# Row groups of heads and summed maxima in the attention layers, and a head-mixing layer on VectorE

## The diff under test

The queries and keys of layers 0 and 2 are written by DMA to stacks in DRAM during the projection, each head with its own rows: one row for the maximum (zero for queries, one for keys), three times the head's columns, and zeros up to 32 or 64 rows. A unit loads QA and KA from there; the masked copies of the keys are gone, and layer 0 projects 64 key columns instead of 256. A product takes its head's rows alone, at the row position of that head. DVE reduces two 512-column banks in one instruction. ACT copies the negated transposed maxima from PSUM to QM, and POOL adds QM to QA. The exponential takes one bank at a time, with three banks for ST. The loops are written out. In layer 3, DVE does the rotation, all products with v, and the sums; q, k, v and their products lie so that the innermost run of a product is contiguous, and the division by the softmax sum comes after the sum over v.

```diff
+def start_phase(core, next_raw, next_bias, stacks, fill):
...
+                e.wait_ge(filled, 2)
+                for Qs, Ks, hd, blank, stacked in stacks:
+                    for n, to in enumerate((Qs, Ks)):
+                        to = to.rearrange("b n r s -> (b n) r s")
+                        units, used = to.shape[0], 1 + 3 * hd
+                        e.dma_start(to[:, 0, :], fill[0:units, n, :]).then_inc(blank[2 * n], 16)
+                        e.dma_start(to[:, used:, :], fill[0:units, 0:1, :].broadcast_to([units, to.shape[1] - used, S])
+                                    ).then_inc(blank[2 * n + 1], 16)
...
+                if stack is not None:
+                    Qs, Ks, hd, blank, stacked = stack
+                    for n, piece in enumerate(blank):
+                        e.wait_ge(piece, 16)
+                    for n, (b, (dst, half, m)) in enumerate((b, x) for b in range(B) for x in tiles):
+                        e.wait_ge(fm_lo, n + 1)
+                        to, parts = (Qs, (0, 0, 1)) if dst is q else (Ks, (0, 1, 0))
+                        rows = rows_of(dst)
+                        heads = rows // hd
+                        for j, part in enumerate(parts):
+                            e.dma_start(to[b, heads * half:heads * (half + 1), 1 + hd * j:1 + hd * (j + 1), :],
+                                        dst[part][0:rows, at_of(dst, b, half), :].bitcast(F32)).then_inc(stacked[b], 16)
...
+def attention_phase(core, tag, stacks, stacked, V, O, heads, hd, o_at, residual_bias, next_raw, blank=()):
...
+    NU = B * 8
+    NM = 2 * G
...
+    plan = []
+    for u in range(-2, NU + 1):
+        ahead = [("max", u + 1, i) for i in range(NM // 2, NM)] + [("max", u + 2, 0), ("turn", u, 0)] + \
+            [("max", u + 2, i) for i in range(1, NM // 2)]
+        plan += [x for x in ahead if x[0] == "turn" or 0 <= x[1] < NU]
+    number = {item: n for n, item in enumerate(plan)}
...
-        SM = ph.ps("SM", [P, RING, S])
-        ST = ph.ps("ST", [P, 4, S])
+        SM = ph.ps("SM", [P, 2, 2, S])
+        ST = ph.ps("ST", [P, 3, S])
         PV = ph.ps("PV", [P, S])
...
+        def pe_max(e, u, i):
             if not live(u):
                 return
+            if i == 0:
+                e.wait_ge(q_in[u % 4], 16 * (u // 4 + 1))
+                e.wait_ge(k_in[u % 4], 16 * (G if shared else 1) * (u // 4 + 1))
+            qt, g0 = divmod(2 * i, G)
+            out = claim(e, ("max", u, i))
+            for n, g in enumerate((g0, g0 + 1)):
+                rows = slice(R * g, R * g + KU)
+                e.matmul(out[:, n, :], QA[rows, u % 4, qt * P:(qt + 1) * P], KA[rows, u % 4, :],
+                         start=True, stop=True, tile_position=(R * g, 0)).then_inc(sm_ready, 1)
+        def dve_max(e, u, i):
             if not live(u):
                 return
+            qt, g0 = divmod(2 * i, G)
+            if i == 0:
                 need(e, mt_ready, u - 1)
+            e.wait_ge(sm_ready, 2 * (u * NM + i + 1))
+            to = MX[:, u % 2, qt, :].rearrange("p (g r) -> p g r", g=G)[:, g0:g0 + 2, 0]
+            e.tensor_reduce(to, SM[:, number["max", u, i] % 2], AXX, ALU.max).then_inc(mx_done, 1)
+        def pe_turn(e, u):
+            out = claim(e, ("turn", u, 0))
+            if live(u + 1):
+                e.wait_ge(mx_done, (u + 2) * NM)
+                for qt in range(4):
+                    mm = e.transpose(out[:, 0, qt * P:(qt + 1) * P], MX[:, (u + 1) % 2, qt, :], core.ident[:])
+                mm.then_inc(mt_ready, 1)
+            if live(u - 1):
+                e.wait_ge(ot_done, u)
+                for qt in range(4):
+                    mm = e.transpose(out[:, 1, qt * P:(qt + 1) * P], OT[:, (u - 1) % 2, qt * P:(qt + 1) * P], core.ident[:])
+                mm.then_inc(to_ready, 1)
...
+        def part(a, s):
+            return (a, s) if G == 4 else (a % 2, 2 * s + a // 2)
+        def pe_scores(e, u, s, a):
             if not live(u):
                 return
+            if s == 0 and a == 0:
+                e.wait_ge(m_done, u + 1)
+            n = u * n_st + 4 * s + a
+            need(e, exp_done, n - 2)
+            g, kt = part(a, s)
+            rows = slice(R * g, R * g + KU)
+            e.matmul(ST[:, n % 3, :], KA[rows, u % 4, kt * P:(kt + 1) * P], QA[rows, u % 4, :],
+                     start=True, stop=True, tile_position=(R * g, 0)).then_inc(st_ready, 1)
+        def act_exp(e, u, s, a):
+            n = u * n_st + 4 * s + a
+            e.wait_ge(st_ready, n + 1)
+            if a == 0:
+                need(e, pv_step, u * NS + s - 1)
+            e.activation(PT[:, s % 2, a, :], ST[:, n % 3, :], ACT.Exp).then_inc(exp_done, 1)
...
+                    need(e, st_ready, (u - 3) * n_st)
+                    e.dma_start(QA[:, u % 4, :].bitcast(F32), Qs[b, G * h:G * h + G].rearrange("g r s -> (g r) s")
+                                ).then_inc(q_in[u % 4], 16)
+                    if shared:
+                        for g in range(G):
+                            e.dma_start(KA[R * g:R * g + R, u % 4, :].bitcast(F32), Ks[b, h]).then_inc(k_in[u % 4], 16)
+                    else:
+                        e.dma_start(KA[:, u % 4, :].bitcast(F32), Ks[b, G * h:G * h + G].rearrange("g r s -> (g r) s")
+                                    ).then_inc(k_in[u % 4], 16)
+                for piece in blank:
...
+                for u in range(NU):
+                    e.wait_ge(qm_done, u + 1)
+                    e.tensor_tensor(QA[:, u % 4, :], QA[:, u % 4, :].bitcast(F32), QM[:, u % 2, :],
+                                    ALU.add).then_inc(m_done, 1)
+                    values(u + 3)
...
+                for u in range(-1, NU + 1):
                     for s in range(NS):
+                        for a in range(4):
+                            if live(u):
+                                act_exp(e, u, s, a)
+                            if (s, a) == ((3, 0) if G == 4 else (1, 3)) and live(u + 1):
+                                e.wait_ge(mt_ready, u + 2)
+                                need(e, m_done, u)
+                                e.activation(QM[:, (u + 1) % 2, :], SM[:, number["turn", u, 0] % 2, 0, :], ACT.Copy,
+                                             scale=-1.0).then_inc(qm_done, 1)
+                            if (s, a) == (1, 0) and u >= 1:
+                                e.wait_ge(pv_step, u * NS)
+                                need(e, to_ready, u - 2)
+                                e.activation(OT[:, (u - 1) % 2, :], PV[:], ACT.Copy).then_inc(ot_done, 1)
...
+                for u in range(-2, NU + 1):
+                    if G == 4:
+                        between = [[4], [5], [6], [7], [8], ["turn"], [9], [10, 11]]
+                    else:
+                        between = [[2], [3], [4], ["turn", 5]]
+                    for s in range(NS):
+                        for half in range(2):
+                            for a in (2 * half, 2 * half + 1):
+                                pe_scores(e, u, s, a)
+                            for x in between[2 * s + half]:
+                                if x == "turn":
+                                    pe_turn(e, u)
+                                else:
+                                    pe_max(e, u + 1 + x // NM, x % NM)
+                        pe_pv(e, u if s else u - 1, s - 1 if s else NS - 1)
...
-        NB = 6
+        NB = 4
-        RO = ph.sb("RO", [P, 3, 2 * D])
+        RO = ph.sb("RO", [P, 2, 2 * D])
-        AVP = ph.sb("AVP", [P, 2, H * HD * H])
+        AVP = ph.sb("AVP", [P, H * HD * H])
+        AVS = ph.sb("AVS", [P, H, HD])
+        rc = ph.sb("rc", [P, 2, H])
...
-                        x = qk_ps[:, s, :].rearrange("p (g c r) -> p c g r", c=8, r=2)
+                        x = qk_ps[:, s, :].rearrange("p (g h c r) -> p c r g h", g=2, c=8, r=2)
-                            r = RT[:, s, f, :].rearrange("p (g c r) -> p c g r", c=8, r=2)
+                            r = RT[:, s, f, :].rearrange("p (g c r h) -> p c r g h", g=2, c=8, r=2)
...
-                for i in range(NT + 4):
-                        e.tensor_tensor(r[:, 0], tc[:, 0], ts[:, 1], ALU.subtract)
-                        e.tensor_tensor(r[:, 1], ts[:, 0], tc[:, 1], ALU.add).then_inc(ro_done, 1)
-                        av_product(e, t, 0, pool_heads(t)).then_inc(av_done, 1)
...
+                def rotate(t):
+                    e.wait_ge(rt_done, t + 1)
+                    need(e, prd_done, t - 1)
+                    tc = RT[:, t % 2, 0, :].rearrange("p (g r h) -> p r g h", r=2, h=H)
+                    ts = RT[:, t % 2, 1, :].rearrange("p (g r h) -> p r g h", r=2, h=H)
+                    r = RO[:, t % 2].rearrange("p (g r h) -> p r g h", r=2, h=H)
+                    e.tensor_tensor(r[:, 0], tc[:, 0], ts[:, 1], ALU.subtract)
+                    e.tensor_tensor(r[:, 1], ts[:, 0], tc[:, 1], ALU.add).then_inc(ro_done, 1)
+                def qk_products(t):
```

(172 more changed lines are left out.)

299 lines of the change are left out of this document (51 added, 248 removed).

## The program it belongs to

```python
# layer 0: 32 query heads of 8 columns, 8 key and value heads shared by 4 query heads each
sim = jnp.einsum('bghnc,bhsc->bghns', q, k)            # (4, 4, 8, 512, 512)
o = jnp.einsum('bghns,bhsc->bghnc', jax.nn.softmax(sim, axis=-1), v)
# layer 2: 16 heads of 16 columns, 64 (batch, head) pairs
attn = jax.nn.softmax(jnp.einsum('gqd,gkd->gqk', q, k) * norm, axis=-1)
ctx = jnp.einsum('gqk,gkd->gqd', attn, v)
# layer 3: q and k rotated; every token attends over its own 16 heads
qk = jnp.einsum('bshd,bstd->bsht', q, k) / jnp.sqrt(jnp.float32(D))
out = jnp.einsum('bsht,bstd->bshd', jax.nn.softmax(qk, axis=-1), v)
```

## The kernel as it stood

| What | us |
|---|---|
| Median of three runs (lowest to highest) | 2283.64 (2282.48 to 2285.09) |
| The profiled execution, and its span in the trace | 2285.52, and 2284.3 |
| Busy over the span: PE, DVE, ACT, POOL | 1879.9, 1671.7, 868.0, 793.9 |
| Start and layer 0 projection, 0 to 69 us: PE, DVE, ACT busy | 41.1, 23.5, 16.3 |
| Layer 0 attention, 69 to 485 us: PE, DVE, ACT, POOL busy | 416.0, 371.5, 256.5, 138.0 |
| Layer 2 attention, 1350 to 1400 us: PE, DVE, ACT, POOL busy | 48.9, 46.7, 30.6, 16.7 |
| Layer 3 head mixing, 1850 to 1900 us: PE, DVE, ACT, POOL busy | 30.5, 49.8, 7.9, 40.1 |

### One profiled run, no edit

One profiled execution on the slowest core, in us unless ns is written; L12 is line 12 of the kernel. 1 busy time (PEld: TensorE's weight loads), 2 busy tenths in 40 slices (PEclk: granted clock), 3 DMA queues, 4 the chain that ended last, 5 costly groups with the idle time before them and its releaser, 6 DMA issues. The chain is left out here.

```text
span 2284.3 us, 30486 instructions
## 1 busy us (share of the span) xinstructions
PE 1879.9 (82%) x9294; PEld 1282.7 (56%) x9294; DVE 1671.7 (73%) x2860; ACT 868.0 (38%) x1593; POOL 793.9 (35%) x808
## 2 busy tenths in 40 slices
PE   7899999996979899899916899989988555307898
PEld 5455555554867766566505455557856444307786
DVE  3788888866656636666454899974469999986676
ACT  2366666654523322233212466653332121003321
POOL 0532323313121232100081433340258878755101
PEclk9799999997989989999958899999988776757899
DMA  2111111110000181212120222210000000011000
GB/s 91 42 29 34 28 28 34 28 56 17 1 8 1 43 351 51 76 61 61 47 69 10 63 54 52 54 40 17 1 6 3 5 14 17 5 23 65 5 15 19
DMA packets 86711, 92.70 MB, mean 41 GB/s; under 512 B 44865, under 2 KB 66881, under 8 KB 84674
## 3 DMA queue, kind: packets, MB, share of 16 engines
q1 hardware_dynamic: 82210, 78.44, 12.0%
q0 software_dynamic: 4384, 12.78, 1.7%
HBM read 45.22 MB, written 20.81 MB: 29 GB/s over the span
## 5 line engine op out<-in xcount | busy, mean ns | idle before, releaser
L527 DVE TENSOR_REDUCE l0a_MX_s<-l0a_SM 128x1 f32<-128x512 f32 x512 | 334.6, 688 | 45.1 <-PE l0a_SM L515 41.9
L566 ACT ACTIVATE l0a_PT<-l0a_ST 128x1024 f32<-128x1024 f32 x256 | 248.3, 1021 | 168.6 <-PE l0a_ST L555 168.6
L1691 POOL TENSOR_TENSOR l3a_AVP_s<-l3a_SC_s,l3a_VV_s 128x3840 f32<-128x3840 f32 (+1 forms) x16 | 217.9, 13622 | 73.0 <-DVE l3a_OO_s L1834 73.0
L678 POOL TENSOR_TENSOR l0a_KA_s<-l0a_KR,l0a_mask_s 128x512 fp32r<-128x512 f32 x128 | 129.1, 1039 | 313.3 <-DMA l0a_KR<-l_k_hi_s 302.8
L1739 PE MATMUL l3a_sc<-l3a_PRD_s,ident 128*128 128x256 f32 x512 | 138.4, 437 | 114.9 <-DVE l3a_PRD_s L1799 114.9
L515 PE MATMUL l0a_SM<-l0a_KA_s,l0a_QA 96*128 96x512 f32 x512 | 201.6, 440 | 11.0 <-POOL l0a_KA_s L678 11.0
L1739 PEld LDWEIGHTS l3a_sc<-l3a_PRD_s,ident 128*128 128x128 f32 x512 | 113.2, 224 | 137.0 <-DVE l3a_PRD_s L1799 117.9
L527 DVE TENSOR_REDUCE l2a_MX_s<-l2a_SM 128x1 f32<-128x512 f32 x256 | 166.9, 687 | 12.5 <-PE l2a_SM L515 7.4
L515 PEld LDWEIGHTS l0a_SM<-l0a_KA_s,l0a_QA 96*128 96x128 f32 x512 | 96.3, 193 | 138.7 <-DVE l0a_MX_s L527 89.0
L566 ACT ACTIVATE l2a_PT<-l2a_ST 128x1024 f32<-128x1024 f32 x128 | 127.4, 1022 | 95.2 <-PE l2a_ST L555 95.2
L555 PE MATMUL l0a_ST<-l0a_QA,l0a_KA_s 128*128 128x512 f32 x512 | 161.1, 397 | 0.0
(11 more groups left out here) (474 smaller groups left out, 4666.5 us busy)
## 6 DMA issues: line engine op xcount, KB each, us to landing
l1e_wall_s<-l_w SPq DMA_DIRECT2D x8, 1536.0 KB, 18.5
l_gathered<-l1e_zero_s SPq DMA_DIRECT2D x1, 4992.0 KB, 18.9
l1e_Xg_s<-l_gathered SPq DMA_DIRECT2D x39, 128.0 KB, 2.2
l_results<-l1e_Yb_s SPq DMA_DIRECT2D x39, 128.0 KB, 1.7
l0a_QA<-l_q_hi_s SPq DMA_DIRECT2D x64, 64.0 KB, 2.0
l0a_KR<-l_k_hi_s SPq DMA_DIRECT2D x64, 64.0 KB, 2.0
l2a_QA<-l2x_q_hi_s SPq DMA_DIRECT2D x64, 64.0 KB, 2.0
l2a_KR<-l2x_k_hi_s SPq DMA_DIRECT2D x64, 64.0 KB, 2.0
```

The costliest lines, as they stand in the source:

```text
L527: e.tensor_reduce(MX[:, r % 2, qt, g:g + 1], SM[:, slot("max", cu, 4 * c + i), :], AXX, ALU.max).then_inc(mx_done, 1)
L566: e.activation(PT[:, s % 2, 2 * half:2 * half + 2, :], ST[:, 2 * half:2 * half + 2, :], ACT.Exp).then_inc(exp_done, 1)
L678: e.tensor_tensor(KA[:, r, g, :], KR[:, r % 2, :], mask[:, g:g + 1].broadcast_to([P, S]), ALU.mult).then_inc(ka_ready, 1)
L1691: return e.tensor_tensor(out, a, v, ALU.mult)
```

## Expected

The prediction took ACT to become the bound in layer 0's attention. From 2284 us it took 48 (layer 0) and 80 (layer 3) and added 10 (stacks): about 2166, stated as 2170 us, between 2105 and 2240 eight times in ten.

## On the chip

The edit cost 4.5% of the run time.

The changed kernel takes 2388.60 us (median of four, 2373.32 to 2396.72) against 2284.06 us (median of four): the ratio is 1.045, interval 1.0398 to 1.0503. It is slower. The profiled execution is the shortest of the four; its mean granted clock of PE is 0.822 of full speed, and the longer ones have 0.813, 0.811 and 0.808.

A forecast was written before the change was run, and what follows sets the result against it.

The forecast's parts named there:

- ACT becomes the bound in layer 0, 11.5 us a unit, 48 us less: Layer 0 attention: ACT at 10.8 us, with waits 11.5 instead of 13.0 a unit, 32 units, 48 us less.
- the strongest way to the other side: Layer 0 attention: products on 25 or 49 rows get PE's lower clock, 17 us a unit, about 2330 us; slower: 0.10.
- More work would fill PE's gaps and bring the clock back: Layer 0, rival for the repeated product: more work fills PE's gaps, clock above 0.9, about 2290 us; no chance given.
- Layer 2 gains nothing, 7.5 us a unit: Layer 2 attention: negated copy and 1.04 us POOL addition leave ACT idle; about 7.5 us a unit against 7.3.
- The stacks add 10 us: Ahead of the first units of layers 0 and 2: added DMA writes, 10 us in all after the shorter projection.
- Layer 3 gives 80 us: Layer 3 loop: DVE alone, without POOL holding it up, takes 16.5 instead of 23.5 us a middle tile; 80 us less.

## Review

### Why the prediction was wrong

The main cause: PE was granted its lower clock, 1.2 GHz, through most of layer 0's attention, because the change lets its products of queries with keys fill 25 of the array's 128 rows instead of 96 and 128. The stage went from 431.1 to 557.1 us, its clock from 0.98 to 0.65. With the maxima's products put on all 128 rows, and nothing else touched, the clock was 1.00 in the middle of the stage (0.96 over it), the stage took 480.2 us, and the kernel 2298.00 us instead of 2388.60. With the same products, also one after the other, on 25 rows (layer 2: 49) the clock was 0.50, the stage took 662.4 us and the kernel 2587.38 us.

- *ACT becomes the bound in layer 0, 11.5 us a unit, 48 us less.* This is the step that failed, and it had two faults. PE, busy 429.12 of this stage's 431.10 us before, had no term in it: the step took the full clock for granted though only 25 rows are used. The lower clock was named as the strongest way to the other side, with a unit of 17 us and 2330 us in all (its own terms, with the stacks, add up to 2342), at a chance of 0.10. That is what happened: the stage took 17.4 us a unit. And at the full clock a unit took 12.64 us, not 11.5, against 13.16 before. The prices of single instructions were right (reduction 1.223 us, exponential 0.605), but ACT's 16 exponentials partly overlap, four in 2.07 us, so that ACT was busy 9.24 us of the 12.64 and not 10.8, and it waits for PE again after every PV. PE was busy 10.92 us: it goes through scores, maxima and PV in the order of the program, and ACT has three banks of scores to live on. At 12.64 us the gain would have been 0.5 us times 32, about 17 us; by this estimate the lower clock cost about 126 + 17 = 143 us.
- *More work would fill PE's gaps and bring the clock back* would have been the easy explanation. It doesn't hold in layer 0: with one product of each pair repeated on its own 25 rows PE was recorded busy 100 of 100 us and the clock was 0.50.
- *Layer 2 gains nothing, 7.5 us a unit.* It lost 35.3 us. The mechanism was right, the size off: with the maxima's products on 64 rows, 15 of them zeros, the clock was 0.95 over the stage, and a unit still took 7.93 us and the stage 270.0 us against 245.0 before. The chain that does it, in the changed kernel: negated copy, POOL, scores, exponential.

```profile
1502.10 0.64 ACT L689 ACTIVATE l2a_QM_s<-l2a_SM 128x512 f32<-128x512 f32 x1
1502.83 1.33 POOL L668 TENSOR_TENSOR l2a_QA<-l2a_QA,l2a_QM_s 128x512 fp32r<-128x512 f32 x1 [3.08 <-ACT l2a_QM_s L689]
1504.21 0.50 PE L600 MATMUL l2a_ST<-l2a_QA,l2a_KA 49*128 49x512 f32 x2 [0.92 <-POOL l2a_QA L668]
1504.75 2.07 ACT L608 ACTIVATE l2a_PT<-l2a_ST 128x512 f32<-128x512 f32 x4 [2.00 <-PE l2a_ST L600]
```

  ACT stands still here for about 2 us in every unit (2.00 in these lines); POOL's addition took 1.33 us, not 1.04. About 10 of the 35 us are left for the clock, 0.87 over the stage, an estimate.
- *The stacks add 10 us.* They added 23.3 us ahead of layer 2 and 5.5 at the start. DVE's last copy of the projection ends at 1386.46, and SyncE goes on issuing the stack's writes, about 1 us each, to 1407.8; the attention phase starts only then, and its first product waits for its keys until 1418.3.
- *Layer 3 gives 80 us.* It gave 100.9, and with the new head mixing alone the kernel took 2182.81 us. That DVE and POOL held each other up fits: a 256-column multiplication of DVE took 9.55 us beside POOL's product, and one of the same size takes 0.41 without it. The layout changed along with it, and no run parts the two. A tile took 15.54 us instead of the 16.5 foreseen.

The trade is thus one layer's gain of about 100 us against about 206 us lost in the two attentions and their stacks. What stays open is what of a product PE's clock goes by. Its rows count, even those that hold zeros (layer 2: 0.51 with 49, 0.95 with 64). But the same 25 and 49 rows in pairs side by side had 0.65 and 0.87, one after the other on one row group 0.51 both, and with one 49-row product of each pair repeated layer 2 had 0.94. And in layer 0 neither 64 rows (0.51) nor one all-row product added to each pair (0.68) was enough; in both runs PE also waits at each change of rows, as it does with both products on all rows (0.96), and no run tells what made the difference.

The Trainium skill, "TensorE: Matmul & The Clock Gate", section "Part 1: The HAM clock gate", puts the clock down to how busy PE has been. The traces here don't bear that out for products on few rows: PE is recorded busy 100 of 100 us at 0.50. A change between the whole array and a row group costs PE time: the product after it started 0.73 us after the one before it, at the lower clock, against 0.43 us without a change. The Trainium skill, "TensorEngine Tiling (Array Packing)", section "Key Properties", says that changing the tiling mode drains PE. The trace agrees, as far as a later start shows it.

### What to carry to other kernels

Before packing small products into row groups, price the stage at both clocks: PE can be recorded busy all the time and have 1.2 GHz, as here with 25 rows. Read the granted clock by stage after such a change, and try the same products on more rows, zeros among them. Keep separate gains separate: here one layer's rewrite was worth 100 us on its own, and the whole was slower.

### What the runs showed of the hardware that was not expected

- Rows that hold nothing but zeros bring PE's clock up: with 64 instead of 49 rows for the maxima's products, one after the other, layer 2's stage had 0.95 instead of 0.51, and took 270.0 us instead of 384.1.
- Products on few rows get more of the clock side by side than one after the other. With each pair on two row groups layer 2 had 0.87 over its stage, with both on the first head's 49 rows 0.51, and layer 0, on 25 rows, 0.65 against 0.51.
- A change between the whole array and a row group costs PE a wait, about 0.3 us at the lower clock. With one all-row product added to each pair, and two such changes with it, the kernel took 2480.66 us; with the same product added on its own head's rows it took 2407.78, although the clock in layer 0 was lower then (0.56 against 0.68).
- POOL's addition of 128x512 took 1.28 us in layer 0, 0.24 us more than its masked copy of the same shape before.
